# A masked-attention kernel: the addition of the leaky relu's second part for the last quarter of each row tile, moved from GpSimd to VectorE

## The diff under test

The addition of stage 4 is split between two engines. GpSimd keeps the additions of chunks 0, 1 and 2 of each tile, and its copy into `row_max` now waits for the masked maximum itself. VectorE gets a new function `do_last_leaky` with lag 11, which adds relu to chunk 3, 1024 of the 4096 columns; in a step it stands behind the shift and ahead of the row sum. A new semaphore `last_leaky_ready` counts these additions. ScalarE's waits are rewritten: relu of chunk 1 and the exponential of chunk 3 wait on the new semaphore, the others on the old one with three counts per tile.

```diff
+        last_leaky_ready = sem("last_leaky_ready")
...
+        LAST_LEAKY_LAG = 11
...
             def leaky(i, s, c):
-                q = QUARTERS * i + c
                 part = probs[:, s, HALF * c:HALF * c + HALF]
-                pool.wait_ge(relu_ready, q + 1)
+                pool.wait_ge(relu_ready, QUARTERS * i + c + 1)
                 nc.gpsimd.tensor_tensor(part, part, relu[:, c % 2, :], ALU.add).then_inc(leaky_ready, 1)
...
                     for c in range(QUARTERS):
-                        if exists(i):
+                        if exists(i) and c < QUARTERS - 1:
                             leaky(i, s, c)
-                        if exists(i) and c == QUARTERS - 1:
-
+                        elif exists(i):
+                            pool.wait_ge(masked_ready, QUARTERS * i + QUARTERS)
+                            settled(pool)
                             nc.gpsimd.tensor_copy(row_max[:, bass.ds(i, 1)],
...
                 act.wait_ge(masked_ready, q + 1)
-                if not (isinstance(q, int) and q < 2):
-                    act.wait_ge(leaky_ready, q - 1)
+                if c >= 2:
+                    act.wait_ge(leaky_ready, (QUARTERS - 1) * i + c - 1)
+                elif c == 1 and not first(i):
+                    act.wait_ge(last_leaky_ready, i)
+                elif not first(i):
+                    act.wait_ge(leaky_ready, (QUARTERS - 1) * i)
...
-                act.wait_ge(leaky_ready, QUARTERS * i + c + 1)
+                if c < QUARTERS - 1:
+                    act.wait_ge(leaky_ready, (QUARTERS - 1) * i + c + 1)
+                else:
+                    act.wait_ge(last_leaky_ready, i + 1)
...
+            def do_last_leaky(j, r):
+                off, u = back(r, LAST_LEAKY_LAG)
+                i = 2 * j + off
+                if u or not exists(i):
+                    return
+                dve.wait_ge(relu_ready, QUARTERS * i + QUARTERS)
+                part = probs[:, off % 2, N - HALF:N]
+                nc.vector.tensor_tensor(part, part, relu[:, 1, :], ALU.add).then_inc(last_leaky_ready, 1)
...
                     do_masked(j, r)
                     do_max(j, r, 1)
+                    do_last_leaky(j, r)
                     do_tail(j, r, 0)
```

## The program it belongs to

```python
hw = hidden[None, :, :] * W[:, None, :]
e = jnp.einsum('knd,md->knm', hw, hidden) + b[:, None, None]
e = jax.nn.leaky_relu(e, negative_slope=0.2)
alpha = jnp.where(adj == 1, e[0], -9e15)
...
alpha = jax.nn.softmax(alpha, axis=-1)
x = _layernorm(x + alpha @ hidden, axis=-1)
```

## The kernel as it stood

| what | value |
|---|---|
| median of 3 runs | 519.98 us (519.35 to 520.79) |
| the profiled execution | 519.51 us |
| its span in the profile | 517.6 us |
| granted TensorE clock, mean | 0.98 |
| busy TensorE / VectorE / ScalarE / GpSimd | 471.8 / 388.0 / 452.4 / 466.2 us |
| additions on GpSimd (L312) | 128, 307.1 us busy |
| masks on GpSimd (L305) | 128, 137.0 us busy |
| HBM traffic | 69.21 MB read, 2.10 MB written |

### One profiled run, no edit

The page is one execution under the profiler, slowest core; times in us unless marked ns, Lnnn a source line. Parts: engine busy times, 40 slices in busy tenths (PEclk is TensorE's granted clock), DMA queues, the critical chain, the costliest instruction groups (busy, mean ns, idle before and its releaser), DMA issues.

```text
span 517.6 us, 13143 instructions
## 1 busy us (share of the span) xinstructions
PE 471.8 (91%) x3882; PEld 358.5 (69%) x3882; DVE 388.0 (75%) x891; ACT 452.4 (87%) x690; POOL 466.2 (90%) x361
## 2 busy tenths in 40 slices
PE   5859969999999999999999999999999999999880
PEld 4327747777777777777777777777777777777670
DVE  1878968878787778878787778878787778878880
ACT  3868967999999999999999999999999999999960
POOL 0699998999999999999999999999999999999701
PEclk9998998999999999999999999999999999999996
DMA  7923444233444443333444443333444443320000
GB/s 231 354 81 147 163 169 161 73 128 142 168 167 167 167 162 127 119 120 141 167 167 167 167 162 128 114 122 143 167 167 167 167 162 125 118 96 5 5 8 13
DMA packets 14208, 71.51 MB, mean 138 GB/s; under 512 B 1776, under 2 KB 9968, under 8 KB 9968
## 3 DMA queue, kind: packets, MB, share of 16 engines
q1 hardware_dynamic: 13520, 71.31, 38.2%
q10 hardware_dynamic: 672, 0.00, 0.1%
HBM read 69.21 MB, written 2.10 MB: 138 GB/s over the span
## 4 chain that ended last, share of the span: by engine, by line
POOL 60%; issue 24%; PE 6%; SPq 2%; DVE 2%; DMA 2%; POOLq 2%; ACT 0%; DVEq 0%
POOL probs L312 43%; POOL mask L305 15%; DMA adj<-in_adj 2%; PE work_ps L479 2%; PE work_ps L454 2%; SPq L254 1%; POOL var_eps L317 1%; SPq L251 1%; PE work_ps L481 1%; POOL row_max L334 1%; PE score_ps L415 1%; POOLq L303 1%; DVE flag_parts L827 1%; PE score_ps L417 1%; PE score_ps L416 1%
## 5 line engine op out<-in xcount | busy, mean ns | idle before, releaser
L312 POOL TENSOR_TENSOR probs<-probs,relu 128x1024 f32<-128x1024 f32 x128 | 307.1, 2399 | 3.3 <-ACT relu L593 3.1
L735 DVE SCALAR_TENSOR_TENSOR probT_lo<-work_ps,probT_hi 128x512 f16<-128x512 f32 x256 | 174.9, 684 | 49.1 <-ACT probT_hi L619 43.5
L479 PE MATMUL work_ps<-xparts,probT_hi 128*128 128x256 f16 x1024 | 195.0, 274 | 9.6 <-DVE probT_lo L735 7.2
L481 PE MATMUL work_ps<-xparts,probT_lo 128*128 128x128 f16 x1024 | 182.7, 220 | 0.0
L454 PEld LDWEIGHTS work_ps<-ident,probs 128*128 128x128 f32 x1024 | 127.4, 141 | 53.6 <-issue 4.0
L619 ACT ACTIVATE probT_hi<-work_ps 128x512 f16<-128x512 f32 x256 | 151.7, 592 | 14.4 <-PE work_ps L454 5.5
L454 PE MATMUL work_ps<-ident,probs 128*128 128x128 f32 x1024 | 154.5, 274 | 4.5 <-ACT probs L608 3.8
L305 POOL TENSOR_SCALAR mask<-adj 128x1024 bf16<-128x1024 int32 x128 | 137.0, 1071 | 18.2 <-DMA adj<-in_adj 15.8
L593 ACT ACTIVATE relu<-probs,relu_bias 128x1024 f32<-128x1024 f32 x128 | 146.4, 1144 | 7.2 <-POOL probs L312 5.8
L608 ACT ACTIVATE probs<-probs,shift 128x1024 f32<-128x1024 f32 x128 | 146.2, 1142 | 0.1
L755 DVE CUSTOM_DVE_ANT_0 probs<-score_ps,mask,chunk_max 128x1024 f32<-128x1024 f32 x96 | 122.2, 1272 | 1.6 <-POOL mask L305 1.1
(11 more groups left out here) (58 smaller groups left out, 205.8 us busy)
## 6 DMA issues: line engine op xcount, KB each, us to landing
adj<-in_adj SPq DMA_DIRECT2D x31, 2048.0 KB, 7.7
x<-in_x SPq DMA_DIRECT2D x4, 512.0 KB, 10.6
adj<-in_adj SPq DMA_DIRECT2D x2, 1024.0 KB, 11.9
out<-normed SPq DMA_DIRECT2D x32, 64.0 KB, 1.6
w_col<-in_L_gnn_W ACTq DMA_DIRECT2D x1, 2.0 KB, 4.7
b_all<-in_L_gnn_b ACTq DMA_DIRECT2D x1, 2.0 KB, 7.4
```

The source lines that it names most:

```text
L312: nc.gpsimd.tensor_tensor(part, part, relu[:, c % 2, :], ALU.add).then_inc(leaky_ready, 1)
L479: nc.tensor.matmul(mixed_ps[:, 0:2 * D], hi, xparts[:, m, :], start=(m == 0), stop=False, skip_group_check=True)
L481: last = nc.tensor.matmul(mixed_ps[:, 0:D], lo, xparts[:, m, 0:D], start=False, stop=(m == TILES - 1), skip_group_check=True)
L735: nc.vector.scalar_tensor_tensor(out=probT_lo[:, g % 4, :], in0=trans_ps[:, g % 3, :], scalar=PROB_SCALE, in1=probT_hi[:, g % 4, :], op0=A ...
```

## Measured

New time over old: 0.9775, so faster.

The changed kernel takes **508.86 us** (median of 4 runs, 507.87 to 509.47) against 520.38 us for the kernel before (4 runs, 519.35 to 521.38): a ratio of 0.9775 [0.9749, 0.9800], faster. The forecast was 511.0 us in a range of 502 to 519. The profiled execution took 507.87 us with a span of 506.0; before they were 519.5 and 517.6.

A forecast was written before the change was run, and what follows sets the result against it. GpSimd was taken to bound the kernel, 14.56 us a tile. From 519.5 us: 9.7 less in the middle, 1.1 more at the end, 0 at the start, giving 510.9, forecast 511 us, range 502 to 519.

The forecast's parts named there:

- The middle: Steady tiles: shorter relu-to-offset path gives 14.41 and 13.99 us in turn, 0.36 a tile, 27 tiles, 9.7 us less.
- free path: Start of ScalarE's relu of chunk 1 to VectorE's offset, GpSimd not late: 4.57 us, against 5.14 and 4.72.
- next late: Limit after the change: same path started by ScalarE's relu in the loop-end tile, TensorE itself (13.98 us) in the other.
- VectorE's addition for nothing in the middle: VectorE's new addition, 1.07 us, falls inside GpSimd's pause in each steady tile and costs nothing.
- The cover: VectorE's waits for ScalarE before low parts of steps 12 and 14, 0.30 and 1.02 us, absorb its new addition.
- The end: Last tile: VectorE's one addition lies on the path, 1.1 us more.
- The start: First tiles: VectorE's early addition up to 3.0 us more, shorter first deviation wait up to 3.2 less; taken as 0.
- TensorE's pace everywhere: Rival, steady tiles: path short enough that every tile takes 13.98 us, 501.7 us in all; chance 0.15.
- One mask in the way: Rival, steady tiles: GpSimd's last mask starts late, VectorE pays 2.04 us, gain eaten, about 519 us; chance 0.12.
- VectorE behind an addition: Rival, steady tiles: VectorE waits on average 1.19 us for GpSimd's addition of chunk 0, 528.5 us; chance 0.13.

The follow-up runs named there:

- the early deviation: Changed kernel with GpSimd's deviation of tile i - 3 behind its addition of chunk 0 instead of chunk 1: 499.49 us, 499.34 in a repeat; same edit on kernel before: 515.60.
- the later addition: Changed kernel with the lag of VectorE's addition at 12 in place of 11, behind the masked maximum of chunk 1: 545.74 us, 1.0503 of before.

## Looking back

### Why the prediction was right, and where its sum was off

**The middle: right in mechanism, nearly in size.** I forecast 14.41 and 13.99 us in turn from the free path of 4.57; 14.42 and 14.00 came, and 4.57. The gain a tile is 8.99 / 26 = 0.35 us for a forecast 0.36. That the path bounds the changed kernel is shown by the early deviation; before the change it was not the path alone, since the same edit left the pace of the kernel before at GpSimd's own 14.56 us. But I counted 27 tiles and there are 26: the last passed in 14.00 us before the change too. I had taken the free path from just that tile and not asked what it says of the count. So 9.0 us for 9.7. What I named as next late, the same path started by relu and TensorE in the other tile, is what the early deviation then showed: with the addition of chunk 1 off the path both tiles go at TensorE's pace.

**VectorE's addition for nothing in the middle: right.** Leaving it out changes no interval by over 0.02 us. The cover was named as waits of 0.30 and 1.02 us: the first is gone and the second is 0.28, so 1.04 us of 1.32 are used up. The maximum of chunk 1 ends at 253.23, 0.61 us ahead of its score matmul at 253.84; I had 0.65 left. The Trainium skill, SBUF — State Buffer, section Who interferes with whom, excludes the two engines for a whole instruction, and the trace of the later addition agrees with it (2.72 us for 1.22). But the rule has no price until the phases are read: both engines follow relu and TensorE's steps, so the same rule costs nothing at one step and 36.9 us at the next.

**The end: right.** 1.1 us forecast, 1.14 measured, and it goes when the addition goes.

**The start: the term that was mis-sized.** I took 0 between ends of +3.0 and -3.2 us; from the first mask to the offset of tile 1 it was -2.5. The 0 was a choice and no sum, so that the total came out near is in part luck. Both effects were there at once, and both had another size than I gave them. The loss is 2.1 us in that stretch, by the edit that moves tile 0's addition and nothing else; with the addition left out the first offset comes 2.3 us earlier. VectorE itself was delayed by more than my 3.0: its next masked maximum came 4.2 us later against the first mask, because the addition took 3.14 us and not 1.07 (I priced it with GpSimd at rest, though GpSimd works without pause there), less 1.11 us in which it would have waited for a mask anyway. But only 1.7 us of that reached TensorE's first mix. The gain should then be 2.5 + 2.1 = 4.7 us from the unrounded stages, if the addition costs nothing in its new place, and relieving GpSimd by the early deviation in the kernel before gave 4.6 in the same stretch. Of these 4.6 the offset of tile 0 has 3.2 (57.68 us after the first mask for 60.90), as I had read from VectorE's first wait. The other 1.4 lie in the next interval, 16.93 us before and 15.52 then, which I had not looked at. TensorE's clock falls in it, right behind the idle time that the same late offset makes. The forecast had no term for the clock, and these runs don't separate its share of the 1.4 from that of GpSimd's lateness.

**What no step could hold.** The first mask came 1.1 us earlier because the first transfer of `adj` landed earlier. It comes between 12.33 and 13.75 us in the profiles of all these kernels, whatever their edits, so I don't count this to the change. Without it the profiled executions differ by 10.5 us, and the medians, across sets and so roughly, by 10.3 to 10.7 if the 508.86 is held against the kernel before in the later sets (519.16 to 519.51). The forecast's sum was 8.6 less: it lacked the start's 2.5 and had 0.7 too much in the middle. One slip stands beside it: a tenth of a us a tile is 2.7 us either way, so with the two ends of the start it gives 505 to 517 and not 506 to 515; the range of 502 to 519 does not rest on it.

**The rivals.** TensorE's pace everywhere did not come, since the path stayed at 4.57, but the early deviation brought it about: 13.95 us between offsets. One mask in the way: the mask ended 0.47 us ahead of VectorE's addition, so it stayed a near miss. With the early deviation it did come, by the longer additions in most tiles, and cost nothing (last section). VectorE behind an addition: it did not come, and one step later it does. I had put its price at the wait beyond 1.0 us; the wait of 2.73 - 1.22 = 1.5 us should then give 0.5 us a tile over before, but it is 15.50 - 14.56 = 0.9. The two are not quite the same case, since one step later the maximum of chunk 1 stands ahead of the addition and no longer behind it. What stands behind it there is ScalarE's relu, for which I saw 2.7 us of room, and it waits up to 1.6 us: a way to pay that I had put at nothing, so the rival looks under-priced.

### What to carry to other kernels

When two engines exclude each other, look for the pause that the semaphores already make in one of them, read its edges off the trace, and put the other's new instruction there: here the place of 32 equal instructions was worth some 37 us. What an engine that is always late gives back when relieved is not its saved work (2.37 us a tile here) but how far the path behind it gets shorter (0.35), and the remaining path is then worth cutting: one line that moved a small operation ahead of an addition gave another 9.4 us, 6.8 of them in the steady tiles, where the same line gave nothing as long as the engine's load was the bound. Look at the first tile separately: an order that fits the steady state can stand in the way of the pipeline's filling, and behind a long wait there TensorE's granted clock is worth a look.

### What the runs showed of the hardware that was not expected

- **Turns go down to the smallest instruction.** At the start of the changed kernel GpSimd's copy of 128x1 took 1.17 us at 31.66, where it takes 0.18 in the middle: it stood behind VectorE's low part of x (30.73 to 32.78), which had itself waited for the mask of 29.69. The four instructions end one after the other, by turns.
- **A short wait of this kind can be free.** With the early deviation 27 of VectorE's 32 additions took 1.41 to 1.59 us in place of 1.22. The one at 245.91 took 1.42; GpSimd's mask had begun at 245.20 and ended at 246.25. So GpSimd was in the way for 0.2 to 0.4 us, and TensorE was still busy 60.00 of 60 us.
- **TensorE's clock differs between kernels at the same place of the program.** Around 77 us it was 0.57 in the kernel before and 0.59 with VectorE's addition left out, behind a stretch of 4 us in which TensorE was busy 0.02 and 1.74 us. It was 1.00 in the changed kernel, behind one of 2.69.
- **The start varies by more than several of the effects measured here.** The landing of the first `adj` transfer moved by 1.4 us between profiles; for an edit worth 1 or 2 us at the start, times from the first mask tell more than times from the span's start.
